# A graph layer, linear attention and a mixture of experts on one core: the first graph weight is applied before the aggregation instead of after it, and the middle of the kernel is reordered

## The chip, the core and the metric

The kernel runs on one core of a Trainium2 chip. The core has five engines that run side by side and meet at semaphores: TensorE (PE in the profile; PEld is its weight load), VectorE (DVE), ScalarE (ACT), GpSimd (POOL) and SyncE (SP, here only a queue for transfers). TensorE writes its products to PSUM, eight banks of 128 x 512 float32 values, called `ps[:, bank, ...]` in the code; DVE and ACT carry them from there to SBUF. The metric is the device time of one execution in microseconds (us), median of several.

## The reference, cut to what matters

There are 1250 nodes with 512 features and 20000 edges. `_layernorm` takes mean and variance over the features.

```python
xn = _layernorm(x)
agg = segment_sum(xn[src], dst, num_segments=1250)
gnn = relu((xn + agg) @ G1 + b1) @ G2 + b2

q = xn @ Wq.T + bq ; k = xn @ Wk.T + bk ; v = xn @ Wv.T + bv      # 8 heads of 64 columns
q = softmax(q over the 64 columns of a head) * 64 ** -0.5
k = softmax(k over the nodes)
context = einsum('hnd,hne->hde', k, v)
mix = einsum('hnd,hde->hne', q, context)

x = x + gnn + mix
y = _layernorm(x)
logits = y @ Wg + bg ; e = argmax(logits) ; score = softmax(logits)[e]
x = x + score * (relu(y @ W1[e] + b1[e]) @ W2[e] + b2[e])          # one of 8 experts for each node
```

## The kernel before, in words

The 1250 nodes are ten tiles of 128 rows. Every large matrix product is done in float16 with each float32 operand held as a high part and a low part: `three` (L346 to L350) issues high x high, high x low and low x high, so a product over 512 inputs is 12 matmuls for each output tile. Each such pair is made by two evictions: ACT copies the PSUM tile to float16 (the high part), then DVE subtracts that from the PSUM tile (the low part). A weight half (512 KB) is loaded by SP into one of two stage buffers, and `w_part` on ACT and then on DVE makes its two parts (L647, L904).

The sum over the edges is a matrix product too: `at` is the transposed count matrix A (1280 x 1320 in float16) plus the identity, and (A + I) xn is a product of exact counts with the two parts of xn. The counts are made by matmuls of one-hot matrices. DVE writes the one-hots of a group (`one_hots`, L965), PE counts the group in 8 matmuls (`count_group`, L379), ACT copies the counts to `at` (`counted`, L680). There are 30 groups with two buffers, and they are placed between the other work.

The program is written out for each engine in order; nothing is scheduled by a tool. PE's order is:

1. front: ten tiles of xn are turned (L353) to give `xt`, once the layer norm (two groups, of tiles 0 to 4 and 5 to 9) has made them; between them go the small matmuls of the edge table;
2. keys (L403): `xt` times Wk, 12 blocks (4 groups of 128 columns by 3 chunks of nodes), with count groups and the turning of the exponentials (`turn_e`) of the group before;
3. queries (L433 to L445): ten tiles `q_rows`, each followed by the turning `turn_q` of an earlier tile and a count group. For each tile DVE adds the bias and takes the maxima (`q_first`), ACT takes eight exponentials (`q_exps`), DVE the reciprocals (`q_second`), POOL multiplies (L319), PE turns it, ACT and DVE write its two parts (`q_turned`);
4. products (L448): the turned softmax of the keys against xn (4 x 10 x 3 matmuls of 512 columns), then their product with Wv, which is the context (L478);
5. aggregation (L502): 12 blocks of 20 matmuls, whose results are evicted into the two parts of `xt` again (L773, L1106);
6. first layer (L514): 12 blocks of 12 matmuls of G1 with that `xt`, then relu and the two parts `rt` (L783, L1123), with the loads of expert weights between them;
7. second layer (L528): for each tile G2 and the queries times the context, the residual sum, the second layer norm, the turning (`turn_2`) and the gate;
8. tail: choice of experts, gathering of rows, 17 tiles of expert work, scattering of rows.

In stage 2, ACT takes the exponentials of one group of keys, DVE takes the reciprocal of their sum and ACT multiplies by it (L706 to L711) before PE may turn them. POOL makes the low part of xn (L308) and adds b2 to x (L314).

## Time and profile before

| what | value |
|---|---|
| median of 3 runs | 367.07 us (366.71 to 368.54) |
| profiled execution, its time | 366.85 us |
| profiled execution, its span | 365.1 us |
| PE busy | 288.1 us, 79% of the span, 2159 matmuls |
| PEld busy | 179.3 us, 49% |
| DVE busy | 240.7 us, 66% |
| ACT busy | 173.2 us, 47% |
| POOL busy | 74.0 us, 20% |
| chain that ended last | PE 51%, DVE 24%, ACT 11%, DMA 6%, issue 4% |
| mean granted clock of PE | 0.911 of full |

The span runs from the first to the last instruction; the time of the execution is 1.75 us longer. Busy time is the union of an engine's instructions. A busy PE is not a PE at its peak, since a matmul's record is longer than the distance to the next one. The chain that ended last is followed back from the last instruction to what released each step, so its shares say which engine set the end, and where.

### The profile page before, as it was taken

The page shows a single profiled execution, that of the slowest core. Times are in us where ns is not written, and L with a number is a line of the kernel's source. Part 1 is how long each engine was busy: PE and PEld are TensorE (multiplying, and loading weights), DVE is VectorE, ACT ScalarE, POOL GpSimd, SP SyncE. Part 2 cuts the span into 40 slices and gives each one's busy share as a digit, 9 for nine tenths or more (in the row PEclk, how much of TensorE's full clock was granted, in tenths as well). Part 3 has the DMA queues.
Part 4 walks back from the last instruction along what each step waited for, and adds up shares of the span by engine and source line. Part 5 has one row for each costly group of instructions (what it writes and reads, how often), then busy time and mean ns, then how long its engine had stood idle before and what let it go on. Part 6 is the DMA issues. An engine that isn't in the chain of part 4 may idle for free.

```text
span 365.1 us, 6532 instructions
## 1 busy us (share of the span) xinstructions
PE 288.1 (79%) x2159; PEld 179.3 (49%) x2159; DVE 240.7 (66%) x470; ACT 173.2 (47%) x418; POOL 74.0 (20%) x72
## 2 busy tenths in 40 slices
PE   0405779998888979989999999698995219999991
PEld 0404346665444435555555554264564117777760
DVE  2999977778877637544543266457777714888882
ACT  1434654779888832223432377722111215666630
POOL 0075890001222210000000000000000043466542
PEclk9965598999999989999999999899998556999998
DMA  7430403000000003001543045566111034244510
GB/s 274 164 119 1 117 0 81 36 0 2 0 4 0 0 0 117 0 2 57 161 129 112 2 118 171 168 236 230 57 59 57 4 78 124 79 135 143 169 58 0
DMA packets 17306, 29.79 MB, mean 82 GB/s; under 512 B 3627, under 2 KB 8107, under 8 KB 17152
## 3 DMA queue, kind: packets, MB, share of 16 engines
q1 hardware_dynamic: 13232, 20.93, 17.8%
q0 software_dynamic: 2800, 7.31, 6.6%
q10 hardware_dynamic: 1248, 1.21, 1.1%
q8 instruction: 16, 0.26, 0.3%
q14 instruction: 10, 0.08, 0.1%
HBM read 24.24 MB, written 7.09 MB: 86 GB/s over the span
## 4 chain that ended last, share of the span: by engine, by line
PE 51%; DVE 24%; ACT 11%; DMA 6%; issue 4%; POOL 1%; DVEq 1%; ACTq 0%; SPq 0%; POOLq 0%
PE ps L508 12%; PE ps L348 10%; PE ps L350 10%; PE ps L349 10%; DMA stage<-w 3%; ACT qf L718 3%; ACT one L718 3%; PE ps L598 2%; PE ps L386 2%; DVE small L886 2%; DVE small L870 2%; DMA X<-x 2%; DVE one L1102 2%; DVE small L988 2%; DVE one L1150 2%
## 5 line engine op out<-in xcount | busy, mean ns | idle before, releaser
L325 POOL DMA_INDIRECT two<-token_rows,small x17 | 17.3, 1019 | 171.8 <-DVE small L1245 162.0
L508 PE MATMUL ps<-one,two 128*128 128x420 f16 (+1 forms) x240 | 42.4, 340 | 0.8 <-DVE one L1085 0.8
L348 PE MATMUL ps<-one 128*128 128x128 f16 (+1 forms) x170 | 36.9, 256 | 1.2 <-DVE one L1259 0.8
L349 PE MATMUL ps<-one 128*128 128x128 f16 (+1 forms) x170 | 37.7, 255 | 0.0
L350 PE MATMUL ps<-one 128*128 128x128 f16 (+1 forms) x170 | 37.6, 255 | 0.0
L348 PE MATMUL ps<-one,wt 128*128 128x420 f16 (+1 forms) x96 | 34.2, 356 | 2.7 <-DVE one L901 2.6
L349 PE MATMUL ps<-one,wt 128*128 128x420 f16 (+1 forms) x96 | 34.0, 354 | 0.0
L350 PE MATMUL ps<-one,wt 128*128 128x420 f16 (+1 forms) x96 | 33.9, 353 | 0.0
L508 PEld LDWEIGHTS ps<-one,two 128*128 x240 | 23.5, 98 | 19.6 <-issue 1.0
L358 PE MATMUL ps<-cst,two 128*128 128x128 f32 x40 | 9.4, 412 | 25.5 <-DVE two L895 19.7
L1102 DVE SCALAR_TENSOR_TENSOR one<-stage,one 128x1024 f16<-128x1024 f32 (+1 forms) x16 | 19.5, 1225 | 12.5 <-ACT one L770 12.5
L970 DVE TENSOR_TENSOR ohb<-csh,keys 128x1024 f16<-128x1024 f16 x30 | 22.9, 764 | 0.0
L386 PE MATMUL ps<-ohk,ohb 128*128 128x110 f16 x240 | 17.0, 212 | 6.9 <-DVE ohk L970 6.9
L970 DVE TENSOR_TENSOR ohk<-csh,keys 128x880 f16<-128x880 f16 x30 | 22.1, 738 | 0.0
L338 POOL DMA_INDIRECT out<-stage,small x17 | 17.1, 1005 | 22.0 <-DVE stage L1281 14.8
L683 ACT ACTIVATE one<-ps 128x440 f16<-128x440 f32 (+1 forms) x30 | 15.9, 531 | 11.7 <-PE ps L386 11.7
L1108 DVE SCALAR_TENSOR_TENSOR one<-ps,one 128x420 f16<-128x420 f32 (+1 forms) x12 | 7.1, 593 | 21.5 <-ACT one L775 21.5
L386 PEld LDWEIGHTS ps<-ohk,ohb 128*128 128x128 f16 x240 | 14.1, 97 | 13.8 <-issue 10.6
L358 PEld LDWEIGHTS ps<-cst,two 128*128 128x128 f32 x40 | 7.7, 217 | 26.2 <-issue 15.8
L835 ACT ACTIVATE two<-two 128x512 f32<-128x512 f32 x17 | 13.8, 813 | 12.9 <-DMA two<-token_rows,small 12.6
L1259 DVE TENSOR_TENSOR one<-ps,one 128x512 f16<-128x512 f32 x17 | 11.8, 692 | 11.7 <-ACT one L823 11.7
L770 ACT ACTIVATE one<-stage 128x1024 f16<-128x1024 f32 (+1 forms) x16 | 16.7, 1052 | 5.6 <-DMA stage<-w 5.6
(190 smaller groups left out, 734.6 us busy)
## 6 DMA issues: line engine op xcount, KB each, us to landing
stage<-w SPq DMA_DIRECT2D x16, 512.0 KB, 4.0
token_rows<-X SPq DMA_DIRECT2D x5, 512.0 KB, 3.8
stage<-g SPq DMA_DIRECT2D x4, 512.0 KB, 3.7
wt<-b2f SPq DMA_DIRECT2D x1, 2048.0 KB, 10.1
X<-x SPq DMA_DIRECT2D x1, 1024.0 KB
stage<-wk SPq DMA_DIRECT2D x2, 512.0 KB, 9.9
stage<-wq SPq DMA_DIRECT2D x2, 512.0 KB, 4.1
stage<-wv SPq DMA_DIRECT2D x2, 512.0 KB, 3.7
```

Of the source, the lines that this page charges most:

```text
L325: pool.indirect_dma_start(out=rb[:, j, :], out_offset=None, in_=token_rows, in_offset=bass.IndirectOffsetOnAxis(ap=token_i[:, j:j + 1], ax ...
L338: pool.indirect_dma_start(out=out, out_offset=bass.IndirectOffsetOnAxis(ap=token_i[:, j:j + 1], axis=0), in_=yf[:, j % YR, :], in_offset=N ...
L348: pe.matmul(o, lhs[0], rhs[0], start=start, stop=False)
L349: pe.matmul(o, lhs[0], rhs[1], start=False, stop=False)
L350: return pe.matmul(o, lhs[1], rhs[0], start=False, stop=stop)
L358: mm = pe.transpose(ps[:, TB + t % 4, k * P:(k + 1) * P], xnf[:, t, k * P:(k + 1) * P], ident)
L386: mm = pe.matmul(ps[:, AB + b, w * KEYS:(w + 1) * KEYS], ohb[:, c, :], ohk[:, c, :], start=(k == 0), stop=(k == WCH - 1))
L508: mm = pe.matmul(o, xn[s][:, a, bass.ds(m * P, P)], at[:, a, n0:n0 + n], start=(a == 0 and s == 0), stop=(a == T - 1 and s == 1))
L718: act.activation(qs[s][:, h * DH:(h + 1) * DH], qs[s][:, h * DH:(h + 1) * DH], ACT.Exp, bias=qmax[:, s % 2, h:h + 1], accum_out=qsum[:, s ...
L770: act.activation(ffh[:, bass.ds(row, 1), 0, :].rearrange("p o n -> p (o n)"), stage[:, s, :], ACT.Copy, scale=WS).then_inc(w_hi, 1)
L970: d = dve.tensor_tensor(o[:, b * GCH:(b + 1) * GCH, :].rearrange("p k (n j) -> p k n j", j=2), csh[:, H_IOTA:H_IOTA + n].rearrange("p (n j ...
L1102: dve.scalar_tensor_tensor(ffh[:, bass.ds(row, 1), 1, :].rearrange("p o n -> p (o n)"), stage[:, s, :], WS, ffh[:, bass.ds(row, 1), 0, :]. ...
```

## The change: what it does

The changed kernel uses (A + I)(xn G1) for ((A + I) xn) G1. The product z = xn G1 is made tile by tile in the front (`z_rows`, 10 tiles of 12 matmuls of 512 columns), evicted in two parts into the space of xn in float32 (`z_high` on ACT, `z_low` on DVE). The aggregation takes z instead of xn and its blocks go through relu straight into `rt` (`a_relu` on ACT, `a_low` on DVE). Stage 6 and the evictions into `xt` after stage 5 are gone.

The order in the middle is new. After the keys come the products at once, for the first two groups in two parts (384 columns, then 128) because the last group of keys is still being turned; then two tiles of queries, the context, and then queries and aggregation in turn: one aggregation block after each second tile of queries, the rest of the first eight after the queries, and the last four between the first four tiles of the second layer. The loops of these stages are written out instead of run by registers.

The layer norm of x is made in three groups (2, 3 and 5 tiles). The weights G1 are loaded first, between the groups of x. All count groups that stood in the query stage now stand in the product stage. The keys aren't multiplied by the reciprocal of their sum any more: DVE takes the reciprocals of all four groups once, and the context is multiplied by them (L1174). b2 isn't added to x on POOL, but goes into the bias of the context (L1105, since the softmax of a query sums to one). The one-hots, the keys and the weights have new places in memory, and five experts' weights are made earlier.

```diff
 # PE, front
+            def z_rows(t):
+                pe.wait_ge(tr_free, t + 1)
+                if t >= 3:
+                    pe.wait_ge(z_free, t - 2)
+                for k in range(K4):
+                    if t == 0 and k % 2 == 0:
+                        pe.wait_ge(w_lo, W_G1 + k // 2 + 1)
+                    mm = three(ps[:, 5 + t % 3, :], [xt[h][:, k, t * P:(t + 1) * P] for h in range(2)],
+                               [wg1[:, h, k, :] for h in range(2)], k == 0, k == K4 - 1)
+                mm.then_inc(z_done, 1)
...
+            for t in range(1, T):
+                if t + 3 < T:
+                    turn_x(t + 3)
+                z_rows(t)
...
 # PE, queries and aggregation
-            with pe.Fori(0, K4) as m:
-                for c, (n0, n) in enumerate(CH):
-                    pe.wait_ge(pj_free, FREE0 + J_1 + NCH * m + c - 1)
-                    for k in range(K4):
-                        mm = three(ps[:, PB + 1 + c, 0:n], [wt[:, WG1, s, k, bass.ds(m * P, P)] for s in range(2)],
-                                   [xt[s][:, k, n0:n0 + n] for s in range(2)], k == 0, k == K4 - 1)
-                    mm.then_inc(pj_done, 1)
+            for t in range(2, T):
+                q_rows(t)
+                turn_q(t - 2)
+                if t % 2:
+                    agg(a)
+                    a += 1
+            turn_q(T - 2)
+            agg(a)
+            turn_q(T - 1)
+            for a in range(a + 1, 2 * K4):
+                agg(a)
...
 # PE, second layer
                 for t in range(2 * g, 2 * g + 2):
                     rows_2(t)
+                    if g < 2:
+                        agg(2 * K4 + t)
...
 # ACT
+            def z_high(t):
+                act.wait_ge(z_done, t + 1)
+                act.wait_ge(xnl_ok, t + 1)
+                act.activation(zz[:, t, 0, :], ps[:, 5 + t % 3, :], ACT.Copy, scale=ZS / WS).then_inc(z_hi, 1)
...
-                act.wait_ge(k_rec, m + 1)
-                act.activation(kf[:, m % 2, 0:N], kf[:, m % 2, 0:N], ACT.Copy, scale=krec[:, m:m + 1]).then_inc(k_norm, 1)
...
+            for t in range(2, T):
+                q_turned(t - 2)
+                q_exps(t)
+                if i < W_G2:
+                    if i == W_E0 + 6:
+                        act.wait_ge(ct_lo, 1)
+                    w_part(i)
+                    i += 1
+                if t % 2:
+                    a_relu(a)
+                    a += 1
...
 # DVE
+            def z_low(t):
+                dve.wait_ge(z_hi, t + 1)
+                dve.scalar_tensor_tensor(zz[:, t, 1, :], ps[:, 5 + t % 3, :], ZS / WS, zz[:, t, 0, :],
+                                         ALU.mult, ALU.subtract).then_inc(z_free, 1)
...
+            for t in range(2, T):
+                q_first(t)
+                if t == 2:
+                    identities(range(T))
+                q_turned(t - 2)
+                if i < W_G2:
+                    w_part(i)
+                    i += 1
+                q_second(t)
+                if t % 2:
+                    a_low(a)
+                    a += 1
...
 # POOL
-            for t in range(T):
-                pool.tensor_tensor(X[:, t, 0:D], X[:, t, 0:D], bc[:, R_B2:R_B2 + D], ALU.add).then_inc(xb_ok, 1)
```

Where instructions stand, before and after. First PE in the front. L358 (before) and L382 (after) turn a tile of xn, L366 and L401 are the small matmuls of the edge table, L374 turns the edge keys, L348 to L350 and L372 to L374 are the three matmuls of `three`. Before:

```order
L366 MATMUL ps<-csh,one 128x1 x9
L358 MATMUL ps<-cst,two 128x128 [waits tr_free,xnf_ok]
L358 MATMUL ps<-cst,two 128x128 x3
L358 MATMUL ps<-cst,two 128x128 [waits tr_free,xnf_ok]
L358 MATMUL ps<-cst,two 128x128 x3
```

and after:

```order
L401 MATMUL ps<-csh,one 128x1 x9
L382 MATMUL ps<-cst,two 128x128 [waits tr_free,xnf_ok]
L382 MATMUL ps<-cst,two 128x128 x3
L372 MATMUL ps<-zone 128x512 [waits tr_free]
L373 MATMUL ps<-zone 128x512
L374 MATMUL ps<-zone 128x512
```

Between the turnings stand now the 12 matmuls of a tile of z (the last three rows are the first of four such triples).

Then DVE in the loop of the queries. L1013/L1152 is `q_second`, L1005/L1144 and L1008/L1147 are `q_first`, L1017/L1156 is `q_turned`, L970 are the one-hots, L991 is `w_part`, L1162 is `a_low`. Before, one tile:

```order
L1013 RECIPROCAL small<-small 128x8 [waits q_exp]
L1004 REGISTER_ALU
L1005 SCALAR_TENSOR_TENSOR one<-ps,bc 128x512 [waits pj_done]
L1007 REGISTER_ALU
L1008 TENSOR_REDUCE small<-one 128x8 [waits pj_free]
L1016 REGISTER_ALU
L1017 ISA [waits tr_hi]
L1017 REGISTER_ALU
L1017 TENSOR_TENSOR two<-ps,two 128x4x128
L970 ISA [waits cnt_win]
L970 TENSOR_TENSOR ohb<-csh,keys 128x1024
L970 ISA
```

and after, one odd tile (an even one has no L1162):

```order
L1144 SCALAR_TENSOR_TENSOR qf<-ps,bc 128x512 [waits q_done]
L1147 TENSOR_REDUCE small<-qf 128x8 [waits q_free]
L1156 TENSOR_TENSOR one<-ps,one 128x4x128 [waits tr_hi]
L991 SCALAR_TENSOR_TENSOR zone<-stage,zone 128x1024 [waits w_hi]
L1152 RECIPROCAL small<-small 128x8 [waits q_exp]
L1162 TENSOR_TENSOR two<-bc,two 128x420 [waits a_free]
```

The one-hots have left the loop, and a half of a weight matrix stands now between a tile's maxima and its reciprocals, waiting for ACT.

Last, ACT in the same loop after the change, an odd tile. L820 is `q_turned`, L815 are the eight exponentials, L692 is `w_part`, L828 and L831 are `a_relu`:

```order
L820 ACTIVATE one<-ps 128x4x128 [waits tr_done]
L815 ACTIVATE qf,small<-qf,small 128x64 [waits q_max]
L815 ACTIVATE qf,small<-qf,small 128x64 x7
L692 ACTIVATE zone<-stage 128x1024 [waits w_in1]
L828 ACTIVATE two<-ps,b1s 128x420 [waits a_done]
L831 ACTIVATE bc<-ps,b1s 128x420 [waits r_lo]
```

Here too the weights follow the exponentials of the tile; before, ACT went from them to the copying of the turned tile and of the counts.

## Rows read from the trace of the kernel before

**Rows 1.** Busy time by stretch: from:to, length, engines (instructions), granted clock, DMA share, GB/s.
```profile
0.00:40.34 40.34, 10.51 (x54) 8.93 (x55) 32.75 (x68) 15.28 (x27) 14.53 (x18) 0.75 0.40 135
40.34:80.41 40.07, 37.35 (x262) 22.53 (x263) 30.60 (x48) 25.86 (x44) 14.33 (x12) 0.91 0.15 44
80.41:132.40 51.99, 43.33 (x279) 23.68 (x276) 37.16 (x68) 41.08 (x188) 10.76 (x10) 1.00 0.00 1
132.40:162.55 30.15, 28.37 (x215) 16.16 (x216) 17.42 (x35) 9.27 (x16) 0.00 (x0) 0.94 0.11 36
162.55:204.83 42.28, 42.28 (x241) 23.55 (x242) 17.65 (x23) 14.20 (x21) 0.00 (x0) 1.00 0.33 99
204.83:234.27 29.44, 25.91 (x145) 13.76 (x144) 17.05 (x26) 22.43 (x34) 0.00 (x0) 1.00 0.40 118
234.27:284.76 50.49, 43.54 (x360) 26.51 (x360) 34.29 (x87) 11.47 (x21) 0.00 (x0) 0.91 0.36 130
284.76:365.10 80.34, 56.83 (x609) 44.17 (x608) 53.81 (x118) 33.63 (x70) 34.40 (x34) 0.84 0.31 90
```

**Rows 2.** Timeline of DVE and POOL in the front: start, us, engine, line, count [idle before].
```profile
20.49 6.32 DVE L886 TENSOR_TENSOR small<-small 128x5 f32<-128x5 f32 x1
...
21.19 5.58 POOL L308 TENSOR_TENSOR two<-two 128x512 f16<-128x512 f32 x5
...
27.25 3.21 DVE L895 TENSOR_SCALAR two<-X,small 128x512 f32<-128x512 f32 x5
```

**Rows 3.** Stretches around changes of PE's granted clock, columns as in rows 1.
```profile
20.00:21.00 1.00, 0.45 (x4) 0.10 (x1) 0.93 (x4) 1.00 (x3) 1.00 (x1) 0.55 0.40 124
...
44.00:45.00 1.00, 1.00 (x8) 0.52 (x6) 1.00 (x2) 0.98 (x4) 1.00 (x2) 1.00 0.00 0
...
130.00:132.00 2.00, 0.00 (x0) 0.00 (x0) 0.80 (x2) 0.39 (x1) 0.70 (x1) 1.00 0.00 0
132.00:134.00 2.00, 1.60 (x7) 1.00 (x8) 0.11 (x1) 0.74 (x2) 0.34 (x1) 0.69 0.00 0
```

**Rows 4.** Timeline of DVE: the maxima of the third and fourth key group.
```profile
71.02 1.45 DVE L988 TENSOR_REDUCE small<-one 128x1 f32<-128x1250 f32 x1 [1.20 <-ACT one L699]
...
80.18 1.46 DVE L988 TENSOR_REDUCE small<-one 128x1 f32<-128x1250 f32 x1 [1.19 <-ACT one L699]
```

**Rows 5.** Chain that ended last, in keys and products: start, us, what.
```profile
63.30 0.60 DVE ohb L970
63.90 0.54 DVE ohk L970
...
81.67 1.43 ACT one L706 x2
83.10 0.48 ACT one L689
...
137.32 0.40 PE ps L386 x8
```

**Rows 6.** Timeline of DVE and ACT, one tile of queries and the next one's start.
```profile
93.11 0.64 DVE L1005 SCALAR_TENSOR_TENSOR one<-ps,bc 128x512 f32<-128x512 f32 x1
94.50 0.35 ACT L718 ACTIVATE one<-one,small 128x64 f32<-128x64 f32 x1 [0.42 <-DVE small L1008]
...
97.42 0.67 DVE L1005 SCALAR_TENSOR_TENSOR one<-ps,bc 128x512 f32<-128x512 f32 x1
```

**Rows 7.** Groups by line and shape: operation, count | busy us, mean ns | idle before, releaser.
```profile
L906 DVE SCALAR_TENSOR_TENSOR wt<-stage,wt 128x1024 f16<-128x1024 f32 x10 | 12.1, 1219 | 1.8 <-ACT wt L651 1.8
...
L651 ACT ACTIVATE wt<-stage 128x1024 f16<-128x1024 f32 x10 | 10.3, 1050 | 3.0 <-DMA stage<-wq 3.0
...
L978 DVE SCALAR_TENSOR_TENSOR one<-ps,one 128x512 f16<-128x512 f32 x8 | 5.5, 689 | 3.8 <-ACT one L689 3.8
...
L790 ACT ACTIVATE two<-ps,b1s 128x420 f32 x8 | 4.8, 604 | 3.6 <-PE ps L350 2.5 <-DVE two L1130 1.1
```

More of the change, by code:

```diff
@@ new lines, in _ @@
+            q = KB - 1
+            for t in range(T):
+                keys_xn(0, t, 0, FE)
+                if t in (3, 7):
+                    count_group(q)
+                    q += 1
+            turn_e(K4 - 1, 0)
+            turn_e(K4 - 1, 1)
+            pe.wait_ge(kp_free, KB)
+            for t in range(T):
+                keys_xn(1, t, 0, FE)
+                if t % 2:
+                    count_group(q)
+                    q += 1
+                if t == 3:
+                    turn_e(K4 - 1, 2)
@@ new lines, in _ @@
+            pe.wait_ge(tr_free, T_Q)
+            for m in range(2):
+                for t in range(T):
+                    mm = keys_xn(m, t, FE, D)
+                mm.then_inc(g_done, 1)
+                count_group(q)
+                q += 1
+            for m in range(2, K4):
+                for t in range(T):
+                    mm = keys_xn(m, t, 0, D)
+                    if t == T - 1:
+                        mm.then_inc(g_done, 1)
+                    if t % 2:
+                        count_group(q)
+                        q += 1
@@ new lines, in _ @@
+            counted(q)
+            counted(q + 1)
+            turned_e(K4 - 1, 0)
+            turned_e(K4 - 1, 1)
+            counted(q + 2)
+            counted(q + 3)
+            turned_e(K4 - 1, 2)
+            for q in range(q + 4, q + 7):
+                counted(q)
+            g_high(0)
+            counted(q + 1)
+            g_high(1)
+            counted(q + 2)
+            w_part(W_E0)
+            for q in range(q + 3, q + 6):
+                counted(q)
+            w_part(W_E0 + 1)
@@ L716, in q_exps @@
+            counted(q + 1)
+            counted(q + 2)
+            g_high(2)
+            w_part(W_E0 + 2)
+            for q in range(q + 3, q + 6):
+                counted(q)
+            w_part(W_E0 + 3)
+            counted(q + 1)
+            g_high(3)
+            counted(q + 2)
+            assert q + 3 == WGROUPS
+            def q_exps(t):
+                s = t % QR
                 act.wait_ge(q_max, t + 1)
                 for h in range(HEADS):
-                    act.activation(qs[s][:, h * DH:(h + 1) * DH], qs[s][:, h * DH:(h + 1) * DH], ACT.Exp, bias=qmax[:, s % 2, h:h + 1],
-                                   accum_out=qsum[:, s % 2, h:h + 1]).then_inc(q_exp, 1)
@@ L752, in _ @@
+            q_exps(0)
+            q_exps(1)
+            act.wait_ge(ct_f, 2)
+            act.wait_ge(ct_zero, 2)
+            for h in range(2):
+                r = slice(h * DH, (h + 1) * DH)
+                act.activation(ctxt[0][r, :, r], ctxf[r, :, r], ACT.Copy).then_inc(ct_hi, 1)
             act.wait_ge(flag_ok, 1)
@@ L796, in _ @@
+            q_turned(T - 1)
+            w_part(W_G2 + 1)
+            i = W_E5
+            for a in range(a + 1, 2 * K4):
+                a_relu(a)
+                w_part(i)
+                i += 1
             act.preload_act_table(ACT.Sqrt)
-            act.wait_ge(pj_done, J_2)
             def turned(g):
@@ new lines, in _ @@
+            dve.wait_ge(k_exp, K4)
+            dve.reciprocal(krec[:, :], ksum[:, :]).then_inc(k_rec, 1)
+            g_low(0)
+            g_low(1)
+            one_hots(q + 1)
+            one_hots(q + 2)
+            w_part(W_E0)
+            for q in range(q + 3, q + 6):
+                one_hots(q)
+            w_part(W_E0 + 1)
+            one_hots(q + 1)
+            g_low(2)
+            one_hots(q + 2)
+            w_part(W_E0 + 2)
+            for q in range(q + 3, q + 6):
+                one_hots(q)
@@ L1056, in _ @@
+            q_second(1)
+            dve.wait_ge(ct_hi, 2)
+            for h in range(2):
+                r = slice(h * DH, (h + 1) * DH)
+                d = dve.tensor_tensor(ctxt[1][r, :, r], ctxf[r, :, r], ctxt[0][r, :, r], ALU.subtract)
+            d.then_inc(ct_lo, 1)
             dve.wait_ge(flag_ok, 1)
@@ L1135, in _ @@
+            i = W_E5
+            for a in range(a + 1, 2 * K4):
+                a_low(a)
+                w_part(i)
+                i += 1
             dve.tensor_scalar(valid, cst[:, C_TOK:C_TOK + T], float(N), None, ALU.is_lt).then_inc(valid_ok, 1)
```

796 lines of the change are left out of this document (393 added, 403 removed).

## The prediction

> **What bounds the kernel now.** I read the busy time by stretch first, then the chain that ended last, then the timeline of DVE and ACT where PE is short of work. In [rows 1] the second column is the length and the next is PE's busy time. Up to 40.3 us PE has 10.5 us of work and DVE 32.8: the front is DVE's (layer norm, turned tiles, edge table, weights). The keys (40.3 to 80.4) and the aggregation (162.6 to 204.8) are PE's, with 37.4 of 40.1 and all of 42.3 us. The queries (80.4 to 132.4) are bound by a chain between DVE and ACT: PE has 43.3 of 52.0, ACT 41.1, and one tile takes from one `q_first` to the next 97.42 - 93.11 = 4.31 us: 1.39 for bias and maxima, then about 2.8 of exponentials, then the reciprocals [rows 6]. The first layer (204.8 to 234.3) has 25.9 us of PE work and 3.5 of waiting at its end, where ACT and DVE are behind with its evictions and the expert weights. The second layer takes 50.5 and the tail 80.3 us.
>
> So up to 284.76 PE has 231.3 us of busy time, and 53.5 without any, 29.8 of which lie in the front.
>
> **The change, part by part.** The sum is made against the span of the profiled execution (365.1; its time is 366.85, and the median of the runs 367.07, 0.2 more). I lay the new order out stretch by stretch. Price of a matmul on PE at full clock: the aggregation has 240 matmuls of 417 columns on average in 42.28 us [rows 1], 0.176 each, so 512 columns cost 0.216, 384 columns 0.162 and 128 about 0.054. A tile of z or of queries is 12 x 0.216 = 2.6, an aggregation block 42.28 / 12 = 3.5, a count group 0.40 [rows 5]. A turned tile (4 transposes) I put at 0.45.
>
> *Front with z.* Work for PE: 10 x 2.6 = 26 us go in here, for 29.4 us of first layer that go out. They can't all be hidden. PE turns a tile three ahead of z, so after z of tiles 0 and 1 it waits for the last layer norm group. Before, DVE begins to write this group at 27.25 [rows 2]. New ahead of that on DVE: two weight parts (2 x 1.2 [rows 7]), two more turned low parts (2 x 0.65, read as the 0.69 of the same kind [rows 7]), one more set of small operations (about 1.4). In its favour: DVE's L886, five columns, took 6.32 us, and ended at 26.81, as POOL's five subtractions (21.19 for 5.58) ended [rows 2]. Now POOL gets its tiles from ACT one at a time, so such a wait is one or two of POOL's 1.1 us: 2.5 instead of 6.3. Sum 27.25 + 2.4 + 1.3 + 1.4 - 3.8 = 28.5. From there PE has 8 tiles of z and 5 turned ones: 8 x 2.6 + 2.3 + 0.5 (edge keys) = 24. DVE has for each tile a turned low part and a z low part (1.4), beside the edge work, two weight parts and one-hots, about 22 in all, ACT 1.8 a tile; so PE sets the pace. PE starts it at half clock: in [rows 3] the clock is at 0.55 in 20 to 21 us, after a stretch almost without matmuls, and back at 1.00 in 44 to 45, when the keys had run for some 3.6 us at half. So 1.8 more, and the keys start at 28.5 + 24 + 1.8 = 54.3; I take **55** instead of 40.3. Bounds: with no wait on POOL and full clock 50; with POOL's ten subtractions (1.1 each) all in DVE's way, 60.
>
> At this place the Trainium skill speaks against the change. What the row shows is a short DVE operation held until POOL's run ended [rows 2]. The page "SBUF — State Buffer", section "Who interferes with whom", has it as a lock: a DVE instruction with two SBUF inputs and a POOL instruction that reads SBUF can't run together, and the second one waits for the first to end. By it the weight parts (two SBUF inputs) and the writing of xn would each wait for a subtraction; this trace agrees for L886.
>
> *Keys.* The maxima of two groups stand 80.18 - 71.02 = 9.16 apart [rows 4], and this is PE: 3 blocks of 12 x 0.176, 3 counts, 10 transposes. Nothing of that changes; the removed multiplication by the reciprocals (ACT) and b2 on POOL only end the slow start. First group 6.4 + 0.8, then 3 x 9.16 and without what follows the last block: **33.8**.
>
> *Keys to products.* A new wait. Before, PE went on with queries. Now the products need all turned exponentials of the first three groups, and ACT writes the last two pieces of group 3 behind the exponential of group 4: eviction 0.6, maxima 1.46 [rows 4], exponential 1.43, copy 0.48 [rows 5], second copy and low part about 1.1. Together **5.2** from the end of the last block, of which PE has 1.2 of work. This loses the clock too, as the wait at 130 did: no PE work in 130 to 132, then the clock at 0.69 in 132 to 134 [rows 3]; over the stretch of the products the mean is 0.94 [rows 1], and 0.06 x 30.15 = 1.8 us are lost.
>
> *Products.* Matmuls 60 x 0.162 + 60 x 0.054 + 60 x 0.216 = 25.9, 19 count groups 7.6, transposes 1.1: 34.6. DVE must bring 18 pairs of one-hots (0.60 + 0.54 [rows 5]), four weight parts, four low parts: 28, so almost as much, in an order with three waits (one-hots behind the last turned group, behind the first two products, and behind a weight part) of 1.7, 0.8 and 0.7 by laying both orders side by side. With 1.8 for the clock it is 39.6, and as the first of these waits falls into the slow part I take **39**. Bounds 36 and 44.
>
> *Queries, context, first eight aggregation blocks.* PE's work is 10 x (2.6 + 0.45) + 2.6 (context, 48 x 0.054) + 0.8 (branch) + 8 x 3.5 = 62. But DVE's order for tiles 2 to 7 is now maxima, turned part, weight part, reciprocals; and ACT makes its weight part after the exponentials. So the next `q_first` comes after 4.31 [rows 6] + 1.05 (ACT) + 1.22 (DVE) [rows 7], 6.6 us, and on odd tiles after the relu pair (0.6 + 0.5) and its low part, 7.2. A pair takes 13.8, while PE has 2 x 3.05 + 3.5 = 9.6 for it. Loads, the counts and PE are off the path. From the end of the products: two tiles and context 8.9, `q_first(2)` starts at 12.4 behind the context's parts; tiles 2 to 7 take 3 x 13.8; tile 8 takes 4.3, and its turning waits until 59.5 for POOL's product; then come block 5 of the eight, the last turned tile, and the last three blocks: 59.5 + 4 x 3.5 + 0.45 = 74; I take **75**. Below, 62 if the weights cost nothing; above, 80, if each pair pays the clock as well.
>
> *Second layer.* 50.5 [rows 1] + 4 blocks x 3.5, less 1.6 of half clock behind the wait at its start and 1.5 of its 6.9 us without PE work (the norm of the first two tiles); the blocks now cover both. **61.4**. *Tail* unchanged: **80.3**; the expert weights are ready before it.
>
> Sum: 55 + 33.8 + 5.2 + 39 + 75 + 61.4 + 80.3 = 349.7; with 1.75 it is **351.5**, 15.4 below the profiled 366.85. Against before: the first layer -29.4, the keys -5.4 (33.8 for 39.2), from the last block of keys to the second layer -6.1 (119.2 for 125.3, with four blocks fewer), the front +14.7, the second layer +10.9.
>
> **The rivals.**
>
> *A: the loop of queries and blocks runs at PE's pace.* For it: the weights' evictions are off PE's program, two buffers of queries lie between, and PE is the full engine in all stretches next to it [rows 1]. Against: the order given with the diff, where the weights stand in the chain. Price 62 instead of 75: 338.5.
>
> *B: DVE and POOL hold each other in the front.* For it L886 [rows 2]. Price: each of ten subtractions of 1.1 us holds DVE once in the front, 11 in place of 2.5, and ACT's z high part waits for POOL too: +8.5, 360. The rule of the SBUF page named above gives this result if DVE always comes second.
>
> *C: the clock stays low in the front, slower than before.* Place: z of tiles 2 to 9 and their turning, fed in pieces by DVE and ACT. Price: in [rows 3] and [rows 1] the clock was half (mean 0.75 over 40.3 us) as long as PE got short pieces. At half, 8 x (2.6 + 0.45) = 24.4 cost 24.4 more, 1.8 of which is counted: +22.6, 374. It decides from 15.6 us more in the front, that is when over two thirds of z run at 1.2 GHz. Against it: at half clock z takes 5.2 a tile, more than DVE and ACT need to feed it, so PE would have no more pauses and come back. The page "TensorE: Matmul & The Clock Gate", section "HAM oscillation — how this bites in real kernels", has kernels that fall back to the low clock in every round because each round has a wait for data; by it, C holds here if every tile waits, and the loop of queries would be hit as well.
>
> *D: the first layer's time isn't got back*, since the whole is bound by DVE and ACT (240.7 busy on DVE): their sums hardly change. 366. Against it: DVE idles 12 to 25 us in each of the later stretches [rows 1].
>
> **How the numbers follow.** A measurement of this kernel can tell about 0.5% (1.8 us) from no change. My forecast (345 to 357) 0.50; A 0.22; B 0.13; C and other new waits of that size 0.10; D 0.05. Faster: 0.50 + 0.22 + 0.13 = 0.85; same 0.05; slower 0.10. The range 338 to 364 takes in B, most of A and the bounds of front (-5, +5), products (-3, +5) and queries (-13, +5), and leaves out C, D and the low edge of A.
>
> **What would show it.** In the profile after: keys start at 50 to 60, z tiles 2.6 apart after 30, clock back at 1.00 by 34; a wait of 4 us on PE before the first matmul of 384 columns; products of 36 to 44 us; in the query loop `q_first` 6.6 and 7.2 apart in turn and PE waiting once for POOL's product in each pair; no wait at the start of the second layer. It would be wrong if the query loop runs 9.6 a pair (A), if DVE operations of a microsecond last two or more in the front (B), or if the granted clock stays at half past 40 us (C).

## The result, and the profile after

The changed kernel takes 352.24 us, the median of 4 runs (351.47 to 353.26), against 366.99 for the kernel before in the same session: ratio 0.959, 95% interval 0.956 to 0.962. The forecast was 351.5. The profiled execution has a span of 349.6 us, against 365.1.

The page of the changed kernel, its part 1 (busy time, share, instructions), the granted clock from part 2 and the first line of part 4 (the chain that ended last):

```profile
PE 287.0 (82%) x2195; PEld 178.9 (51%) x2195; DVE 231.7 (66%) x471; ACT 167.8 (48%) x413; POOL 61.6 (18%) x62
...
PEclk9998999999899999999879999999995557999998
...
PE 53%; DVE 26%; ACT 13%; issue 3%; DMA 2%; POOL 1%; ACTq 0%; DVEq 0%; POOLq 0%
```

The low clock in the first 40 us of [rows 1] (mean 0.75) is gone from the record; what is left at 5 lies from 262 us on, at the end of the second layer and in the tail. The record is not to be read too closely here: it has 1.00 in the whole of 0.00:27.33, yet six matmuls of the first z tile, from 16.28 on, start 0.43 apart, which is half pace. By stretch, with the columns of [rows 1], the borders now being: the last norm group on DVE, keys, products, queries, second layer, tail:

```profile
0.00:27.33 27.33, 11.29 (x54) 6.54 (x54) 21.20 (x54) 9.83 (x18) 6.47 (x10) 1.00 0.63 215
27.33:53.78 26.45, 25.08 (x121) 12.60 (x121) 18.29 (x37) 12.46 (x22) 9.07 (x9) 0.94 0.14 40
53.78:93.41 39.63, 34.07 (x264) 21.41 (x262) 30.33 (x48) 27.10 (x48) 0.00 (x0) 1.00 0.20 61
93.41:133.87 40.46, 37.23 (x343) 24.12 (x343) 28.76 (x47) 16.36 (x29) 0.00 (x0) 0.96 0.13 40
133.87:207.22 73.35, 65.76 (x374) 35.32 (x371) 42.32 (x77) 50.91 (x198) 11.14 (x10) 0.95 0.23 68
207.22:268.17 60.95, 55.53 (x441) 33.57 (x439) 37.37 (x93) 17.91 (x31) 0.00 (x0) 0.94 0.32 110
268.17:349.60 81.43, 58.00 (x608) 45.33 (x608) 53.40 (x118) 33.24 (x70) 34.91 (x34) 0.84 0.30 88
```

Against [rows 1] the keys start 13.4 us later (53.78 for 40.34), the second layer starts 27.1 earlier (207.22 for 234.27) and takes 10.5 longer, the tail 1.1 longer: together -15.5. PE's busy time hardly changed (288.1 us as the sum over [rows 1], 287.0 now); what went are its waits, 77.0 us before and 62.6 now. Ahead of the keys they were 29.8 us (40.34 - 10.51) and are 17.4 (53.78 - 11.29 - 25.08): of the 14.4 us that went, 12.4 are front in which PE had stood idle and now makes z.

The timeline of DVE, POOL and PE in the front of the changed kernel:

```profile
25.87 1.02 DVE L967 TENSOR_TENSOR small<-small 128x5 f32<-128x5 f32 x1
...
27.33 3.14 DVE L976 TENSOR_SCALAR two<-X,small 128x512 f32<-128x512 f32 x5
...
25.72 1.15 POOL L329 TENSOR_TENSOR two<-two 128x512 f16<-128x512 f32 x1 [5.64 <-ACT two L701]
27.20 1.15 POOL L329 TENSOR_TENSOR two<-two 128x512 f16<-128x512 f32 x1 [0.34 <-ACT two L701]
...
28.70 0.66 PE L382 MATMUL ps<-cst,two 128*128 128x128 f32 x4 [4.39 <-DVE two L976]
29.19 0.58 PE L372 MATMUL ps<-zone 128*128 128x512 f16 x1
...
33.47 0.60 PE L382 MATMUL ps<-cst,two 128*128 128x128 f32 x4
```

The tiny L967 (128x5) takes 1.02 us beside one POOL subtraction; its neighbours of the same shape take 0.17. This is the lock of [rows 2], where 6.32 us went; here it is one subtraction long. PE has waited 4.39 us when it turns the first tile of the last group, and the z tile behind it runs at half clock: its matmuls start up to 0.43 apart, those of the next tile 0.21.

At the start of the products (PE) and in the loop of queries (DVE):

```profile
93.41 0.32 PE L372 MATMUL ps<-one,two 128*128 128x384 f16 x1 [4.20 <-DVE one L1071]
...
146.30 0.69 DVE L1144 SCALAR_TENSOR_TENSOR qf<-ps,bc 128x512 f32<-128x512 f32 x1
...
152.74 0.64 DVE L1144 SCALAR_TENSOR_TENSOR qf<-ps,bc 128x512 f32<-128x512 f32 x1
...
157.87 1.23 DVE L991 SCALAR_TENSOR_TENSOR zone<-stage,zone 128x1024 f16<-128x1024 f32 x1 [3.17 <-ACT zone L692]
...
159.59 0.68 DVE L1144 SCALAR_TENSOR_TENSOR qf<-ps,bc 128x512 f32<-128x512 f32 x1
...
160.63 0.66 PE L509 MATMUL ps<-cst,qf 128*128 128x128 f32 x4 [1.50 <-POOL qf L343]
...
173.91 1.12 PE L509 MATMUL ps<-cst,qf 128*128 128x128 f32 x4 [3.38 <-POOL qf L343]
174.81 5.99 PE L520 MATMUL ps<-one,two 128*128 128x420 f16 x20
```

`q_first` (L1144) starts at 146.30, 152.74 and 159.59, so 6.44 and 6.85 apart. Between, DVE idles for 3.17 us ahead of the weight's low part (L991), since ACT makes the high part (L692) behind the exponentials. Once in each pair but the first PE waits for POOL's product (1.50, 3.38, 0.77); in the first its wait, 1.48, is for DVE. After the wait of 3.38 an aggregation block takes 5.99 us instead of 3.71.

### The profile page after: what moved, and what is told of

It is laid out like the page before. It is cut to its first block, busy times and chain, and to the rows that moved or that the text cites. A ratio compares the mean times of both kernels' runs of the same rounds, so it can differ in the third digit from the quotient of the medians.

```text
span 349.6 us, 6091 instructions
## 1 busy us (share of the span) xinstructions
PE 287.0 (82%) x2195; PEld 178.9 (51%) x2195; DVE 231.7 (66%) x471; ACT 167.8 (48%) x413; POOL 61.6 (18%) x62
## 3 DMA queue, kind: packets, MB, share of 16 engines
q10 hardware_dynamic: 1248, 1.21, 1.2%
## 4 chain that ended last, share of the span: by engine, by line
PE 53%; DVE 26%; ACT 13%; issue 3%; DMA 2%; POOL 1%; ACTq 0%; DVEq 0%; POOLq 0%
PE ps L372 12%; PE ps L373 12%; PE ps L374 12%; PE ps L520 7%; ACT qf L815 6%; DVE zone L991 4%; ACT zone L692 3%; PE ps L421 3%; PE ps L644 2%; DVE zone L1063 2%; DVE small L950 2%; DVE one L1261 2%; DVE small L1147 2%; DVE small L1091 2%; PE ps L596 1%
## 5 line engine op out<-in xcount | busy, mean ns | idle before, releaser
L372 PE MATMUL ps<-zone 128*128 128x512 f16 (+3 forms) x144 | 50.7, 357 | 0.0
L373 PE MATMUL ps<-zone 128*128 128x512 f16 (+3 forms) x144 | 50.6, 357 | 0.0
L374 PE MATMUL ps<-zone 128*128 128x512 f16 (+3 forms) x144 | 50.4, 355 | 0.0
L991 DVE SCALAR_TENSOR_TENSOR zone<-stage,zone 128x1024 f16<-128x1024 f32 x26 | 31.8, 1224 | 24.7 <-ACT zone L692 24.4
L1063 DVE TENSOR_TENSOR zone<-csh,zone 128x1024 f16<-128x1024 f16 (+1 forms) x60 | 35.4, 647 | 0.0
L815 ACT ACTIVATE qf<-qf,small 128x64 f32<-128x64 f32 x80 | 26.7, 334 | 18.1 <-DVE small L1147 18.1
L520 PEld LDWEIGHTS ps<-one,two 128*128 128x128 f16 x240 | 24.2, 101 | 21.6 <-issue 2.6
L692 ACT ACTIVATE zone<-stage 128x1024 f16<-128x1024 f32 x26 | 27.3, 1050 | 1.3 <-DMA stage<-w 1.2
L372 PE MATMUL ps<-one,zone 128*128 128x128 f16 x136 | 25.7, 229 | 0.8 <-DVE one L1377 0.8
L373 PE MATMUL ps<-one,zone 128*128 128x128 f16 x136 | 25.7, 228 | 0.0
L374 PE MATMUL ps<-one,zone 128*128 128x128 f16 x136 | 25.7, 228 | 0.0
L382 PE MATMUL ps<-cst,two 128*128 128x128 f32 x40 | 7.6, 336 | 17.0 <-DVE two L976 17.0
L374 PEld LDWEIGHTS ps<-zone 128*128 128x128 f16 x144 | 14.3, 100 | 14.0 <-issue 1.4
L372 PE MATMUL ps<-one,two 128*128 128x384 f16 (+2 forms) x60 | 18.0, 316 | 4.2 <-DVE one L1071 4.2
L421 PE MATMUL ps<-zone 128*128 128x110 f16 x240 | 17.3, 215 | 4.6 <-DVE zone L1063 4.5
L915 ACT ACTIVATE two<-two 128x512 f32<-128x512 f32 x17 | 13.8, 813 | 14.4 <-DMA two<-token_rows,small 14.3
L421 PEld LDWEIGHTS ps<-zone 128*128 128x128 f16 x240 | 14.5, 99 | 12.1 <-issue 8.4
```

The costliest lines, as they stand in the source:

```text
L372: pe.matmul(o, lhs[0], rhs[0], start=start, stop=False)
L373: pe.matmul(o, lhs[0], rhs[1], start=False, stop=False)
L374: return pe.matmul(o, lhs[1], rhs[0], start=False, stop=stop)
L421: mm = pe.matmul(ps[:, AB + b, w * KEYS:(w + 1) * KEYS], ohb[:, c, :], ohk[:, c, :], start=(k == 0), stop=(k == WCH - 1))
L520: mm = pe.matmul(o, zz[:, a, s, m * P:(m + 1) * P], at[:, a, n0:n0 + n], start=(a == 0 and s == 0), stop=(a == T - 1 and s == 1))
L692: act.activation(LOADS[i][1], staged(i), ACT.Copy, scale=WS).then_inc(w_hi, 1)
```

## The experiments

**The loop of queries.** The forecast priced it at 13.8 a pair because of DVE's order (W); rival A said PE's pace. Two kernels move DVE's work one tile on, so that it is queued behind operations that are ready. First the weight's low part (e1):

```
-                if i < W_G2:
+                if t > 2 and i < W_G2:
```

> One edit on DVE: in the query loop each weight half's low part is made one tile later, so that ACT has long finished its high part (tile t uses the half that ACT made after tile t-1's exponentials). Theory W (the weights stand in the chain from one tile's bias to the next and set the loop's pace): an even tile falls from 6.4 to about 4.4 us, an odd one stays at 6.9, since its relu low part still waits for ACT behind the weights; a pair takes 11.2 instead of 13.3, three pairs save 6.2, time about 346. Theory P (PE's waits for POOL's product and the slow clock behind them set it): the pairs stay at 13.3, time 352.

Measured: 344.85 us (346 expected), ratio 0.941 (0.937 to 0.944). A pair takes 11.0 (`q_first` at 146.19, 150.55, 157.19, 161.55). So the weight's place in DVE's order alone was worth 7.4 us. Then the low part of an aggregation block (`a_low`) as well (e2):

```
+                if t > 2 and t % 2 == 0:
+                    a_low(a)
+                    a += 1
                 if t > 2 and i < W_G2:
...
-                if t % 2:
-                    a_low(a)
-                    a += 1
+            a_low(a)
+            a += 1
```

> As the run before, and also the low part of an aggregation block is made after the next tile's bias and maxima. Theory W: nothing of ACT's weight and relu work is left in DVE's chain, a pair is ACT's own work, 2 x (0.6 + 2.8 + 1.05) + 1.1 = 10.0, close to PE's 9.6; three pairs save 9.9, time 342 to 343, and PE's granted clock stays at full in the loop. Theory P: 352.

Measured: 341.07 (342 to 343 expected), ratio 0.930 (0.927 to 0.932). DVE of this kernel, the same place in the loop:

```profile
146.15 0.69 DVE L1144 SCALAR_TENSOR_TENSOR qf<-ps,bc 128x512 f32<-128x512 f32 x1
...
150.51 0.64 DVE L1144 SCALAR_TENSOR_TENSOR qf<-ps,bc 128x512 f32<-128x512 f32 x1
...
152.42 1.22 DVE L991 SCALAR_TENSOR_TENSOR zone<-stage,zone 128x1024 f16<-128x1024 f32 x1
...
155.99 0.69 DVE L1144 SCALAR_TENSOR_TENSOR qf<-ps,bc 128x512 f32<-128x512 f32 x1 [1.09 <-PE ps L374]
```

The pair is 9.84, L991 no longer waits, and the releaser of `q_first` is now PE (L374). The next pair, as a stretch:

```profile
155.99:165.59 9.60, 9.60 (x54) 5.24 (x53) 7.03 (x12) 9.12 (x39) 1.85 (x3) 1.00 0.37 104
```

PE is busy for all of its 9.60 us, ACT for 9.12: the loop has reached the pace that A named (9.6), with ACT, which the expectation had put at 10.0 and as the limit, close behind. As W and A predicted different things of the changed kernel and it showed 13.3, W is shown there; A's limit lies just behind.

**The front.** POOL's subtractions (low part of xn) replaced by memsets, so the low part is left out (e3):

```
-                    pool.tensor_tensor(xn[1][:, t, :], xnf[:, t, :], xn[0][:, t, :], ALU.subtract)...
+                    pool.memset(xn[1][:, t, :], 0.0)...
```

> POOL's ten subtractions for the low part of xn are replaced by ten clearings of the same places, which read nothing (the low part of xn is left out, zero). Theory S (POOL's reads hold DVE, in single pieces): the operations L976, L967, L1012 and L1016 fall back to what they take alone (2.30 to 1.43 for three tiles, 1.02 to 0.17, 0.78 to 0.18, 1.66 to 0.83), the last layer norm group's first tile comes 3.2 us earlier, the keys too, time 349. Rival B of the prediction (each of ten holds DVE once on the path): 8 us less, 344. No effect at all, 352, if PE waits for something else there.

Measured: 346.53, ratio 0.944 (0.942 to 0.947). DVE and PE of this kernel:

```profile
23.89 0.16 DVE L967 TENSOR_TENSOR small<-small 128x5 f32<-128x5 f32 x1
...
24.51 2.65 DVE L976 TENSOR_SCALAR two<-X,small 128x512 f32<-128x512 f32 x5
...
25.11 0.66 PE L382 MATMUL ps<-cst,two 128*128 128x128 f32 x4 [0.83 <-DVE two L976]
```

PE turns the tile 3.6 us earlier, z behind it runs at full clock (1.7 more), and the keys start at 48.5 instead of 53.8. So POOL's hold on DVE costs 3.6 us up to there, where the forecast had allowed 2.5 and rival B 11, and with the half clock behind PE's longer wait 5.3. That half clock is what the expectation of 349 had left out.

Then z with 3 of its 12 matmuls, the rest left out (e4):

```
-                    mm = three(ps[:, 5 + t % 3, :], ..., k == 0, k == K4 - 1)
+                    if k == 0:
+                        mm = three(ps[:, 5 + t % 3, :], ..., True, True)
```

> z is made with 3 instead of 12 matmuls a tile (three quarters of the product are left out); evictions, waits and order stay. Theory PE (from 28.7 us on PE's matmuls set the pace of the front): 8 tiles x 1.95 = 15.6 us less for PE, until DVE's and ACT's own 18 to 19 us of work in that stretch bind, so the keys start 6 to 8 us earlier, time 345. If DVE sets the pace already: under 2 us, 351.

Measured: 343.39, ratio 0.934 (0.932 to 0.937), and the stretch from the last group to the keys:

```profile
28.70:44.67 15.97, 11.26 (x48) 6.58 (x48) 15.94 (x34) 12.08 (x22) 7.82 (x8) 0.80 0.11 22
```

The keys start 9.1 us earlier (6 to 8 expected), and DVE is busy for 15.94 of 15.97. So PE sets the pace of the front from the last group on, as the forecast had it, and DVE's work there, 15.9 us, is 9 us shorter than PE's 25.1 (28.70 to 53.78 in the changed kernel); the turning itself starts no earlier (28.54), as that is DVE's.

**The clock.** 16 matmuls that nobody reads, into a free bank, in each of PE's two waits (ahead of z tile 2, and ahead of the products) (e6):

```
+                if t == 2:
+                    for r in range(16):
+                        pe.matmul(ps[:, 7, :], xt[0][:, 0, 0:P], wg1[:, 0, 0, :], start=True, stop=True)
...
+            for r in range(16):
+                pe.matmul(ps[:, PB, :], xt[0][:, 0, 0:P], wk_[:, 0, 0, :], start=True, stop=True)
```

> Sixteen matmuls of 512 columns whose results nobody reads are added in PE's order at each of two waits of the changed kernel: ahead of the fourth-last turned tile's wait in the front (24.3 to 28.7 us) and ahead of the first product (89.2 to 93.4 us). They take 3.5 us each at full clock, less than either wait. Theory C (the half clock behind a wait is paid): the tile of z and the first products behind them run at full clock, 1.7 and 1.4 to 1.6 us less, time 349. If the slow clock there is hidden by DVE and ACT: 352.

Measured: 347.77, ratio 0.947 (0.944 to 0.950). Stretches of this kernel behind the two waits (the clock is the third number from the end):

```profile
28.70:34.00 5.30, 5.29 (x29) 2.95 (x30) 5.30 (x12) 2.72 (x5) 2.50 (x3) 1.00 0.19 53
91.75:94.00 2.25, 2.25 (x19) 1.47 (x20) 0.97 (x2) 0.00 (x0) 0.00 (x0) 1.00 0.00 0
```

PE's wait ahead of the products ends 1.7 us earlier (91.75 for 93.41), the first `q_first` 3.3 earlier (133.33 for 136.66), so that each wait had cost 1.7 us of half clock, as forecast (1.8 and 1.8). The first twelve products take 2.11 us, for 3.36 in the changed kernel.

**The end of the keys.** The turned exponentials of group 3 are copied ahead of the exponential of group 4 on ACT, and DVE makes their low parts ahead of a pair of one-hots (e7):

```
+                if m == K4 - 1:
+                    turned_e(m - 1, 1)
+                    turned_e(m - 1, 2)
...
-                if m >= 1:
+                if 1 <= m < K4 - 1:
...
-                    if u >= 1:
+                    if 1 <= u < KB - 1:
...
+            one_hots(KB - 1)
```

> At the end of the keys ACT copies the last two turned pieces of the third group ahead of the exponential of the fourth, and DVE makes their low parts ahead of a pair of one-hots. Theory: the wait ahead of the products (5.4 us from the last block's end) ends 2.2 us earlier, and the products start 2.2 us earlier; part of it may be lost again in the products, where one-hots are waited for: time 350 to 351. If the wait hangs on something else: 352.

Measured: 348.36, ratio 0.947 (0.944 to 0.950). PE of this kernel:

```profile
92.09 0.32 PE L372 MATMUL ps<-one,two 128*128 128x384 f16 x1 [2.13 <-DVE one L1074]
...
94.04 0.56 PE L421 MATMUL ps<-zone 128*128 128x110 f16 x8
```

The wait is 2.13 for 4.20, and the first twelve products take their full-speed time. That was not in the expectation: the clock did not fall behind this shorter wait (nor behind the same one in e8, while behind the 4.20 it fell in e1 to e4 too). The products start 1.3 us earlier (92.09 for 93.41) and not 2.2, since the last block of keys ends later in this order (88.72 for 87.97); the rest of the 3.9 us lies behind their start.

**All together, twice.** The first attempt took DVE's order in the query loop and the end of the keys from above, and also put POOL's ten subtractions behind its gather, back to back, so that they should meet less of DVE (e8):

> Three edits of order together: the query loop with both low parts one place later (341.1 alone), the end of the keys, and on POOL the gathering of edges and all ten subtractions behind it instead of five ahead of it, so that POOL reads nothing while DVE makes the third norm group. Theory: the three add up, 341.1 - 1.5 - 4 (of the 5.7 that clearing instead of subtracting gave) = 335 to 336. If the front's gain is lost because ACT's first part of z waits for POOL, 339.

Measured: 340.45, ratio 0.927 (0.922 to 0.931), a miss. DVE and POOL of this kernel, first the five operations of L978 (shortest/median/longest in ns):

```profile
L978 DVE TENSOR_SCALAR two<-X,small x5: 535/536/7843, 24.2 to 33.4; 128x512 f32<-128x512 f32 x5
...
24.22 9.68 DVE L978 TENSOR_SCALAR two<-X,small 128x512 f32<-128x512 f32 x5
...
24.25 1.17 POOL L332 DMA_INDIRECT one<-edges,small  x1 [22.98 <-DVE small L1025]
25.53 6.70 POOL L329 TENSOR_TENSOR two<-two 128x512 f16<-128x512 f32 x6
```

DVE wrote xn of five tiles in 9.68 us, for 2.65 where POOL reads nothing (above) and 3.14 in the changed kernel. Four of the five operations take their 0.54, one takes 7.84: it started at 24.69, beside the gather, and stood until six subtractions, which followed each other without a pause, had ended (32.23), as L886 did in [rows 2]. What the order had gained (DVE 3 us ahead at L978) was lost, and more. In the changed kernel, where ACT releases the subtractions one by one, the longest of DVE's ten operations of this line takes 1.38; back to back they held one to their end.

The second attempt keeps the changed kernel's order on POOL and takes DVE's order, the end of the keys, and fillers (16 and 7 matmuls) from above (e11):

> The changed kernel with all that paid in the runs before: DVE's weight and a_low parts one tile later in the query loop (341.1 by itself), the keys' end in the other order (3.9 us), 16 unread matmuls in PE's wait in the front and 7 in its wait at the keys' end so that the clock stays up (4.5 us by itself with 16 in each, of which the keys' end already has some 2). POOL's subtractions stand as in the changed kernel, 5 of them behind the gather. If the parts add up: 334.5 to 336. If the edits meet in the same waits: 338.

Measured: **335.3 us**, ratio 0.913 (0.911 to 0.916), 17 us below the changed kernel and the fastest here. Three stretches of it:

```profile
27.33:52.00 24.67, 23.73 (x123) 12.23 (x121) 18.63 (x37) 12.48 (x22) 8.98 (x9) 1.00 0.14 38
...
92.00:130.00 38.00, 34.78 (x334) 22.55 (x332) 28.46 (x46) 17.19 (x30) 0.00 (x0) 1.00 0.16 47
130.00:197.00 67.00, 65.53 (x398) 36.93 (x397) 44.93 (x81) 53.58 (x200) 10.43 (x10) 1.00 0.28 86
```

The clock is at 1.00 in all, and in the loop PE works for 65.5 of 67 us.

**Where the gain came from: the kernel before, taken apart.** The forecast booked the first layer as 29.4 us that go. First, in the kernel before, 3 of the 12 matmuls of each of its blocks (the other 9 left out, e9):

```
-                    for k in range(K4):
+                    for k in range(1):
```

> The kernel before with the first layer (after the aggregation) made with 3 instead of 12 matmuls a block; three quarters of that product are left out, its evictions, expert weights and waits stay. It asks what bounds the 29.4 us that the change removes. Theory: ACT, which has 22.4 us of evictions and weights there, and the loads behind it take over when PE's 25.9 us fall to 6.5, so that only 3 to 6 us go, time 361 to 364; then removing the matmuls alone would not have paid, and the change's gain is that their stretch goes with its evictions. If PE alone sets that stretch: 19 us less, 348.

Measured: 366.95, ratio 0.999 (0.996 to 1.002). Nothing, and a miss. Then the eight expert halves that are loaded and split in that stretch, cut to 64 of 1024 columns (the rest left out, e12), and then both edits at once (e13):

```
+                    if first:
...
+                    else:
+                        sp.dma_start(stage[:, 0, 0:64], w1[0:P, 0:64]).then_inc(w_in[0], 16)
...
-                            expert_part(u + 4, u, c)
+                            expert_part(u + 4, u, c, 64)
```

(`first` is 0 for the four experts, eight halves, of this stretch.)

> The kernel before with the eight expert halves that are loaded and split in the first layer's stretch (204.83 to 234.27) cut to 64 of 1024 columns; the rest of those weights is left out. Theory: the stretch is set by these loads, ACT's copies of them and its evictions (27 us for eight halves of 3.4), PE's own 25.9 comes next; then the stretch falls by 3.5 us and the clock behind it stays up: 362. Rival: PE's matmuls alone set it already, nothing moves: 367.

> As the run before it, and with 3 of the 12 matmuls of each first-layer block left out down to 3 (9 of 12 left out), which by itself moved nothing (366.95). If the first layer's stretch has two limits side by side, PE's matmuls (25.9 us) and the weights' loads and splits (27 us), taking both away shows the whole: it falls to ACT's and DVE's relu pairs, some 16 us, and the kernel to 353 to 355. Rival: the evictions of the relu by ACT (two per block) are the one limit, and it stays at 362 or what the light weights alone give.

Measured: 363.78 for the light weights (362 expected; 0.989, 0.986 to 0.992), 353.64 for both (0.963, 0.961 to 0.965). The stretch 204.83:234.27, one row for each: short matmuls, light weights, both (in this last one the second layer is already under way from 221.62 on):

```profile
204.83:234.27 29.44, 13.00 (x44) 3.69 (x41) 16.90 (x26) 21.74 (x34) 0.00 (x0) 0.64 0.38 115
...
234.41 0.59 PE L348 MATMUL ps<-wt,two 128*128 128x512 f16 x1 [5.56 <-DVE two L1130]
```

```profile
204.83:234.27 29.44, 27.27 (x154) 14.81 (x153) 9.36 (x28) 17.31 (x35) 0.00 (x0) 1.00 0.15 43
...
232.49 0.38 PE L354 MATMUL ps<-wt,two 128*128 128x512 f16 x1 [2.17 <-issue]
```

```profile
204.83:234.27 29.44, 22.33 (x116) 9.78 (x114) 15.22 (x37) 19.52 (x39) 0.00 (x0) 0.88 0.36 132
...
221.62 0.38 PE L354 MATMUL ps<-wt,two 128*128 128x512 f16 x1 [2.39 <-DVE two L1136]
```

With short matmuls PE is busy for 13 of 29.4 us and nothing is gained in the end: the loads of weights and ACT's and DVE's work on them fill the stretch (which of the three was not tried apart). It runs from 205.92, a start 1.1 us later in this trace, to 234.41, so it is 28.5 us long and not 29.4; behind it the second layer runs at half clock up to 240, where the kernel before had 0.60 and then 0.86. With light weights the limit is PE's: 27.7 us (204.79 to 232.49), 1.8 us less to the second layer (232.49 for 234.27), which then also keeps its clock (3.4 in all). With both, the second layer starts 12.6 us earlier and the kernel is 13.5 shorter. So the stretch had two limits within 1 us of each other, 28.5 and 27.7. The change took both away at once: the matmuls went to the front, the weights into other stretches.

Last, b2 alone: folded into the context's bias, in the kernel before, so that POOL's ten additions to x (13.9 us back to back) are gone (e10; the expectation calls x xn):

```
-            for t in range(T):
-                pool.tensor_tensor(X[:, t, 0:D], X[:, t, 0:D], bc[:, R_B2:R_B2 + D], ALU.add)...
...
+                        dve.scalar_tensor_tensor(bc[:, R_BV:...], bc[:, R_B2:...], 1 / HS, bc[:, R_BV:...], ALU.mult, ALU.add)...
```

> The kernel before with one part of the change alone: b2 folded into the context's bias, so that POOL's ten additions of b2 to xn (a run of 13.9 us by 1.4) are gone. If they hold DVE's one-hots of the first key groups (1.0 to 1.7 us there, 0.6 where POOL is idle) and so cause PE's wait of 2.3 us from 51.56 to 53.87 and the half clock behind it (some 1.7 us), the wait goes and the kernel is some 4 us shorter: 363. Rival: the one-hots are late for DVE's own order of work, the wait stays, 367.

Measured: 364.52, ratio 0.993 (0.990 to 0.995), 2.6 us of the expected 4. DVE and PE of the kernel before, and the stretch behind PE's wait:

```profile
52.05 1.67 DVE L970 TENSOR_TENSOR ohk<-csh,keys 128x880 f16<-128x880 f16 x1
...
53.87 0.62 PE L386 MATMUL ps<-ohk,ohb 128*128 128x110 f16 x8 [2.31 <-DVE ohk L970]
...
53.87:58.00 4.13, 4.13 (x20) 2.12 (x21) 4.13 (x5) 2.23 (x3) 0.80 (x1) 0.59 0.01 3
```

and of this one:

```profile
51.72 0.61 DVE L966 TENSOR_TENSOR ohk<-csh,keys 128x880 f16<-128x880 f16 x1
...
52.47 0.56 PE L382 MATMUL ps<-ohk,ohb 128*128 128x110 f16 x8 [0.87 <-DVE ohk L966]
```

In the kernel before these one-hots took 1.06 to 1.67 us beside POOL, and PE waited 2.31 at 53.87. Now they take 0.6 to 0.7 and PE waits 0.87: each operation behind the maxima is shorter. In 53.87:58.00 of the kernel before the granted clock was 0.59, behind the shorter wait here it is 1.00:

```profile
52.47:56.50 4.03, 4.03 (x36) 2.81 (x37) 3.54 (x6) 3.75 (x8) 0.00 (x0) 1.00 0.09 13
```

PE's wait at the end of the keys stands 3.1 us earlier (81.78 for 84.87): 1.4 of wait and 1.7 of half clock. The other 0.87 of the wait stayed, since DVE starts on these operations only behind the maxima; that is what the expectation missed.

## Why the prediction was right, point by point

Each stretch, in us, forecast and measured:

| stretch | forecast | measured | what the runs say |
|---|---|---|---|
| last norm group turned | 28.5 | 28.70 | right by two errors that cancel; hold by POOL costs 3.6 |
| keys start | 55 (parts: 54.3) | 53.78 | PE's pace; DVE 9 us short of it |
| keys | 33.8 | 34.2 (to 87.97) | |
| keys to products | 5.2 | 5.44 | 3.4 in the order of e7 |
| products | 39 | 40.46 | miss of 1.5 |
| queries, context, 8 blocks | 75 | 73.35 | pair 13.28, not 13.8 |
| second layer | 61.4 | 60.95 | |
| tail | 80.3 | 81.43 | miss of 1.1 |
| span | 349.7 | 349.6 | errors cancel |

The agreement of the span to 0.1 is better than the steps are: keys' start (-1.2) and queries (-1.7) were too dear, products (+1.5) and tail (+1.1) too cheap. No stretch was off by more than 1.7 us.

*Front.* The 28.5 of the sum is where DVE begins to write the last norm group, and PE was let start there at once. DVE began at 27.33 and PE turned its first tile at 28.70, so the sum of the terms was 1.2 too dear and the writing of that tile, 1.4, was left out; it is luck that the two cancel. The pace was as laid out: with the turned tiles between them z tiles start 3.03 us apart, without them 2.6. The half-clock term was one z tile, 4.44 for 2.76: 1.7, forecast 1.8. The hold by POOL, put at 2.5, costs 3.6 (2.8 ahead of 27.33 and 0.8 in the writing of the tile), and DVE's work from the last group on, put at about 22, is 16.9 (28.70 to 53.78), so PE was the limit by far more than the 2 us that the forecast gave it. The parts gave 54.3 (with 8 x 2.6 + 2.3 + 0.5 = 23.6 rounded up to 24), nearer to the 53.8 of the trace than the 55 chosen over them.

*B* was right in kind and wrong in size. The rule of the Trainium skill that the prediction quoted (page "SBUF — State Buffer", section "Who interferes with whom") holds for the small operation L967 and for the one-hots (two SBUF inputs). The section counts tensor_scalar among the operations that can enter a two-port mode and then contend; the held L976 and L978 agree with that. Where it speaks of one instruction that blocks another, the run of six subtractions held one DVE operation for all six. And DVE did not always meet a subtraction, or come second: eight of the ten operations of L976 took 0.53 to 0.55 us, two 1.38 and 1.31, each ending 0.3 after the subtraction beside it. Beside the weight part at 16.74, which kept its 1.21, it was POOL that was slowed: its pair of subtractions at 16.86 took 3.21 for 2.3. So B's 11 us were 3.6.

*Queries.* The mechanism is shown by e1 and e2: moving two operations in DVE's order is worth 11 us without changing any work. The pair was over-priced by 0.5: the two tiles take 6.44 and 6.85, not 6.6 and 7.2. A's pace is the limit next in line, which the last kernel reaches.

*Products.* The three waits were put at 1.7, 0.8 and 0.7; PE waits 1.82 (until 104.56) and 0.94 (until 117.40), no third one stands out, and all its idle time is 3.2 (40.46 - 37.23), as in the sum. The parts gave 39.6 and I took 39, as the first wait would fall into the slow stretch; it did not, it came 11 us behind the start. The working was nearer than the choice; the 0.9 that it misses is PE's own busy time, 37.2 for the 36.4 of work and half clock.

*C* fell: from the last norm group on the clock was low for one z tile (stretch 27.33:53.78 has 0.94). As argued, PE at half clock was slower than its feeders: it turns the next tile at 33.47 without a wait, and the tile behind that runs at full clock. The Trainium skill's page "TensorE: Matmul & The Clock Gate", section "HAM oscillation — how this bites in real kernels", describes a fall in each round of a loop with a wait in each; the query loop shows it in part only: of the blocks behind three waits for POOL (1.50, 3.38, 0.77) one ran at half clock, that behind 3.38, and in e3 not even that one.

*D* fell, though its premise was near the truth: the busy time of DVE changed little (240.7 to 231.7), and it is waits that went. The step that the sum had wrong without harm is the cause behind "the first layer -29.4". It was not PE's 25.9 us alone that held this stretch: taking three quarters of them away gives nothing (e9), both limits must go (e13: 13.5). That the total was right is luck at this step, as the change happened to remove both and the sum had not asked; by e9, one that moved only the matmuls and left the weights where they were would have got nothing back there.

Left open: the tail's 1.1 us, and PE's 1.82 and 0.94 us of wait inside the products, were not tried apart.

## What to carry to other kernels

Before booking a stretch as gone with its matmuls, take each of its users away alone, and then together: a stretch in which no engine is busy all the time (PE was for 25.9 of 29.4 us) may have two limits a microsecond apart. In an order written by hand, an operation whose input comes late belongs one round on, behind those that are ready; here that was worth 11 us, where the whole restructuring gave 15. Keep POOL's operations that read SBUF apart where DVE works beside them: back to back they held one DVE operation of 0.54 us for 7.84.

## What the runs showed of the hardware that I had not expected

- One DVE operation waits out a whole run of POOL's subtractions, not one of them: 6.32 us in [rows 2] behind 5.58 of POOL, 7.84 us for an operation of 0.54 in the first attempt at all edits.
- Waits of PE and the clock behind them: after 4.39, 4.20 and 3.38 us in the changed kernel the next work ran at half clock and cost 1.7, 1.7 and 2.3 us; after 2.13 (the keys' end), 2.17 (light weights) and 0.87 it ran at full clock. After 2.31 us in the kernel before it ran at 0.59, and after 2.39 in e13 it fell within 1 us (0.51 in 222.62:226.00). The length of the wait alone does not tell: in e3 the block behind the same wait of 3.38 us in the query loop ran at full clock, as one behind a second such wait did at 181.96. PE of e3:

```profile
168.67 0.66 PE L509 MATMUL ps<-cst,qf 128*128 128x128 f32 x4 [3.38 <-POOL qf L343]
169.16 3.71 PE L520 MATMUL ps<-one,two 128*128 128x420 f16 x20
```

- Unread matmuls in a wait paid here: 4.5 us by the medians (3.4 by the trace up to the tail) for 32 of them, as they end before the wait does (0.94 and 0.75 us of it are left).
